# Rows of the maxima moved from SBUF to SBUF in one transfer each, in place of a store to DRAM and a load

## What was changed

In the fast program the DRAM tensors `mrows0` and `mrows1` go. Before, SyncE stored all 16 rows of `m_turned` to DRAM (`keep_rows`), waited for that store, and loaded the rows back into `queries` (`load_kept`: one transfer in layer 0, two in layer 1). Now `send_rows` issues transfers straight from 8 (layer 0) or 4 (layer 1) partitions of `m_turned` to one partition of `queries`, one for each piece `c`, and in layer 1 one for each half of the heads: two transfers a group in layer 0 and four in layer 1. ScalarE's next copy into `m_turned` now waits until these transfers have landed (`m_in`). In layer 0 all of it is issued ahead of the store of the previous group's output; in layer 1 behind that store and ahead of the values.

```diff
@@ -621,7 +621,7 @@
         out_read = sem("out_read")
         stored = [sem(f"stored{i}") for i in range(2)]
         m_whole = sem("m_whole")
-        m_full, m_read, m_kept = sem("m_full"), sem("m_read"), sem("m_kept")
+        m_full, m_read = sem("m_full"), sem("m_read")
         m_in = [sem(f"m_in{i}") for i in range(SLOTS)]
         mask_in = sem("mask_in")
         mask_k_in = sem("mask_k_in")
@@ -629,8 +629,7 @@
         MSTEPS = 4
         CONSTS = 8 if L0 else 9
         FAST_CONSTS = 6
-        M_LOADS = 1 if L0 else 2
-        mrows = scratch[f"mrows{layer}"]
+        M_LOADS = 2 if L0 else 4
         ROW_STEPS = 2 if L0 else 4
         flag = scratch[f"flag{layer}"]
         STORES = 5
@@ -761,23 +760,16 @@
                     v = scratch["v0"][b, :, kb0:, 64 * G:64 * G + 64] if L0 else scratch["v1"][b, :, :, D * G:D * G + D]
                     sp.dma_start(values_in[G % 2][:, kb0:, :], v).then_inc(v_loaded[G % 2], 16)
 
-                def keep_rows(b, G):
+                def send_rows(b, G):
+
+                    n = G % SLOTS
                     sp.wait_ge(m_read, b * NG + G + 1)
-                    sp.nop(nofuse=True)
-                    wait_at_least(sp, m_in[(G - 2) % SLOTS], b, 16 * M_LOADS * (NG // SLOTS), 16 * M_LOADS * ((G - 2) // SLOTS + 1))
-                    sp.dma_start(mrows[G % 2].rearrange("c (j p) -> (c j) p", p=P), m_turned[:]).then_inc(m_kept, 16)
-
-                def load_kept(b, G):
-                    n = G % SLOTS
-                    sp.wait_ge(m_kept, 16 * (b * NG + G + 1))
-                    if L0:
-                        sp.dma_start(queries[n][EXTRA + 1:EXTRA + 3], mrows[G % 2].rearrange("c (j q) -> c j q", q=SQ)).then_inc(m_in[n], 16)
-                    else:
-                        for part in range(2):
-                            r = 64 * part + COMBOS * D
-                            sp.dma_start(queries[n][r:r + 2, 2 * part:2 * part + 2],
-                                         mrows[G % 2, :, 2 * SQ * part:2 * SQ * part + 2 * SQ].rearrange("c (j q) -> c j q", q=SQ))\
-                              .then_inc(m_in[n], 16)
+                    for c in range(2):
+                        for part in range(M_LOADS // 2):
+                            r, heads = (EXTRA + 1, 4) if L0 else (64 * part + COMBOS * D, 2)
+                            j0 = c * NJ + QB * heads * part
+                            sp.dma_start(queries[n][r + c:r + c + 1, heads * part:heads * part + heads, :].rearrange("c j q -> c (j q)"),
+                                         m_turned[j0:j0 + QB * heads, :]).then_inc(m_in[n], 16)
 
                 load(0, 0)
                 load(0, 1)
@@ -785,8 +777,7 @@
                 load_values(0, 0)
                 load(0, 2)
                 load_values(0, 1)
-                keep_rows(0, 0)
-                load_kept(0, 0)
+                send_rows(0, 0)
                 if following:
                     following.load(sp, t, scratch["x_T"])
 
@@ -797,19 +788,15 @@
                         if there(3):
                             load(*at(3))
                         if L0 and there(1):
-                            keep_rows(*at(1))
+                            send_rows(*at(1))
                         if G:
                             store(sp, b, G - 1)
                         elif not first:
                             store(sp, b - 1, NG - 1)
-                        if L0 and there(1):
-                            load_kept(*at(1))
                         if not L0 and there(1):
-                            keep_rows(*at(1))
+                            send_rows(*at(1))
                         if there(2):
                             load_values(*at(2))
-                        if not L0 and there(1):
-                            load_kept(*at(1))
                 for b in range(B):
                     body(b, b == 0, b == B - 1)
                 store(sp, B - 1, NG - 1)
@@ -1230,7 +1217,7 @@
 
                 def maxima_rows(b, G):
                     act.wait_ge(m_full, b * NG + G + 1)
-                    wait_at_least(act, m_kept, b, 16 * NG, 16 * G)
+                    wait_at_least(act, m_in[(G - 1) % SLOTS], b, 16 * M_LOADS * (NG // SLOTS), 16 * M_LOADS * ((G - 1) // SLOTS + 1))
                     nc.scalar.copy(m_turned[:], rows_psum).then_inc(m_read, 1)
 
                 def read_out(b, G):
@@ -1908,8 +1895,6 @@
         "qp0": dram("qp0", (B, G0, COMBOS, D0, 4, SQ), BF16),
         "kp1": dram("kp1", (B, KV1, 3, K1), BF16),
         "qp1": dram("qp1", (B, G1, 3, D1, 4, SQ), BF16),
-        "mrows0": dram("mrows0", (2, 2, 4 * SQ), BF16),
-        "mrows1": dram("mrows1", (2, 2, 4 * SQ), BF16),
         "v0": dram("v0", (B, P, NKB0, H), F32),
         "v1": dram("v1", (B, P, NKB1, KV1), F32),
         "bias0": dram("bias0_rows", (B, K0), BF16),
```

## The computation

```python
# layer 0
q = (latents @ q_w + q_b).reshape(b, k_len, NH, DH)
kv = (h @ kv_w + kv_b).reshape(b, p + k_len, NH, DH, 2)
attn = jnp.einsum('bkhd,bnhd->bhkn', q, kmat) / DH
attn = jnp.where(full_mask[:, None, None, :], attn, -jnp.inf)
attn = jax.nn.softmax(attn.astype(jnp.float32), axis=-1).astype(q.dtype)
attn_out = jnp.einsum('bhkn,bnhd->bkhd', attn, v).reshape(b, k_len, H)
...
# layer 1
scores = jnp.einsum('bkgld,bksd->bkgls', q, k) * scale
scores = scores + encoder_attention_mask[:, :, None, :, :]
attn = jax.nn.softmax(scores, axis=-1)
out = jnp.einsum('bkgls,bksd->bkgld', attn, v)
```

## Baseline

| | |
|---|---|
| time, median of 3 runs | 1848.81 us (1845.68 to 1854.12) |
| time of the profiled execution | 1841.83 us |
| its span | 1840.1 us |
| busy in it: TensorE / VectorE / ScalarE / GpSimd | 1626.7 / 1426.3 / 1268.5 / 246.1 us |
| TensorE busy, 200 to 550 us (attention of layer 0 and the end of the projections) | 303.86 of 350 us |
| TensorE busy, 785 to 1765 us (attention of layer 1) | 932.90 of 980 us |
| mean granted clock of TensorE in these two stretches | 0.93 and 0.99 of full |

### Its profile

The page is one execution under the profiler, slowest core; times in us unless marked ns, Lnnn a source line. Parts: engine busy times, 40 slices in busy tenths (PEclk is TensorE's granted clock), DMA queues, the critical chain, the costliest instruction groups (busy, mean ns, idle before and its releaser), DMA issues. The chain is left out here.

```text
span 1840.1 us, 39004 instructions
## 1 busy us (share of the span) xinstructions
PE 1626.7 (88%) x14676; PEld 694.6 (38%) x14676; DVE 1426.3 (78%) x1690; ACT 1268.5 (69%) x1864; POOL 246.1 (13%) x596
## 2 busy tenths in 40 slices
PE   6999479899986999289999999999999999999966
PEld 5666134444432443023333333333333333333326
DVE  3777556666634665599999999999999999999928
ACT  2333157677763774068888888888888888888870
POOL 2454301111102021300000000000000000000002
PEclk9999589999997999589999999999999999999998
DMA  5998665545511341212211212212122222221101
GB/s 159 276 279 258 165 149 109 116 106 107 116 40 61 124 134 23 55 37 41 41 40 40 42 41 41 41 41 41 42 42 41 42 42 42 42 42 41 32 24 46
DMA packets 227122, 147.27 MB, mean 80 GB/s; under 512 B 160021, under 2 KB 202133, under 8 KB 226918
## 3 DMA queue, kind: packets, MB, share of 16 engines
q1 hardware_dynamic: 219622, 127.05, 28.7%
q0 software_dynamic: 7296, 17.57, 3.2%
HBM read 103.72 MB, written 36.60 MB: 76 GB/s over the span
## 5 line engine op out<-in xcount | busy, mean ns | idle before, releaser
L1228 ACT ACTIVATE a_probs<-a_psum 128x1024 f32<-128x1024 f32 (+2 forms) x1376 | 1050.6, 806 | 228.6 <-PE a_psum L1121 119.2
L1347 DVE TENSOR_REDUCE a_m_two<-a_psum 128x1 f32<-128x1024 f32 (+1 forms) x768 | 829.8, 1108 | 125.3 <-PE a_psum L1083 117.6
L1083 PE MATMUL a_psum<-a_keys,a_queries 48*128 48x512 bf16 (+2 forms) x2560 | 476.4, 339 | 93.1 <-DVE a_m_two L1347 26.3
L1133 PE MATMUL a_psum<-a_probs,a_values 128*32 128x256 f32 (+1 forms) x8192 | 557.8, 387 | 0.1
L1121 PE MATMUL a_psum<-a_queries,a_keys 50*128 50x512 bf16 (+1 forms) x1664 | 413.9, 384 | 14.2 <-ACT a_probs L1228 3.6
L1351 DVE TENSOR_REDUCE a_m_two<-a_psum 128x2 f32<-128x1024 f32 (+1 forms) x320 | 351.4, 1115 | 43.0 <-PE a_psum L1083 43.0
L1133 PEld LDWEIGHTS a_psum<-a_probs,a_values 128*32 128x32 f32 (+1 forms) x8192 | 211.2, 109 | 257.3 <-issue 168.7
L1083 PEld LDWEIGHTS a_psum<-a_keys,a_queries 48*128 48x128 bf16 (+1 forms) x2560 | 144.5, 95 | 296.3 <-DVE a_m_two L1347 94.5
L1121 PEld LDWEIGHTS a_psum<-a_queries,a_keys 50*128 50x128 bf16 (+1 forms) x1664 | 100.8, 94 | 255.1 <-ACT a_probs L1228 178.7
L1117 PE MATMUL a_psum<-a_queries,a_keys 99*128 99x256 bf16 x768 | 127.0, 281 | 35.6 <-DMA a_queries<-mrows 23.4
L905 POOL COPY a_values<-a_values_in 128x104 f32<-128x104 f32 (+1 forms) x96 | 33.3, 347 | 866.8 <-PE a_psum L1133 829.5
(11 more groups left out here) (120 smaller groups left out, 916.6 us busy)
## 6 DMA issues: line engine op xcount, KB each, us to landing
a_keys<-kp SPq DMA_DIRECT2D x768, 26.0 KB
proj_hT<-in_ctxT SPq DMA_DIRECT2D x16, 800.5 KB, 9.2
mid_mask<-in_mask SPq DMA_DIRECT2D x16, 800.5 KB, 4.3
kp<-proj_pc_k SPq DMA_DIRECT2D x32, 288.0 KB, 4.2
a_keys<-kp SPq DMA_DIRECT2D x32, 288.0 KB
v<-proj_vals POOLq DMA_DIRECT2D x8, 768.0 KB, 4.9
a_keys<-kp SPq DMA_DIRECT2D x32, 192.0 KB
a_queries<-qp SPq DMA_DIRECT2D x32, 192.0 KB
```

Source lines behind the costliest of these rows:

```text
L1083: mm = nc.tensor.matmul(max_psum[:, n % 2, i, at:at + keys_n], queries[slot][r0:r1, j, qb * P:(qb + 1) * P], keys[slot][r0:r1, j % KH, k0: ...
L1133: mm = nc.tensor.matmul(out_psum[32 * j:32 * j + 32, :], values[G % 2][0:rows, fast.FIRST // P + kb, j % KH, :], probs_ring[0:rows, 2 * kb ...
L1228: nc.scalar.activation(probs_ring[0:rows, halves[0]:halves[-1] + 1, :], buf[0:rows, 0:len(halves), :], ACT.Exp).then_inc(probs_ready, 1)
L1347: ins = dve.tensor_reduce(m_two[:, G % 2, jq, at:at + 1], buf, AX.XY, ALU.max)
```

## Measured

The kernel now needs 1.6% less time.

The kernel with the change took 1819.63 us (median of 4, 1818.14 to 1821.40), the kernel before on the same chip 1848.43 us (1845.68 to 1854.12). The ratio is 0.9843 with a 95% interval of 0.9821 to 0.9865: 1.6% faster. The profiled executions, which the rest is read from, took 1821.4 and 1841.8 us and their spans are 1819.7 and 1840.1 us, 20.4 us apart. Lines moved up by 13: what was L1117 is L1104, L1121 is L1108, L1228 is L1215, L1234 is L1221.

What follows compares the result with a forecast made beforehand. The prediction took the two attention stages to hold the time, with TensorE's waits for the maxima's rows only in the first; 9 + 1.5 = 10.5 us off 1848.8 gave 1838 us, range 1830 to 1846.

Steps and rivals of the forecast that it cites:

- Nothing to win in layer 1: Second attention stage: no wait for the maxima's rows at its matmuls, so the shorter way can remove nothing there.
- The stores between the two transfers and one landing go, and the waits with them: First attention stage: one landing (1.4 us median) and five output stores leave the way; most of 20 waits (23.4 us) vanish.
- 9 us of the 14.3 us of smaller waits: First attention stage: of 19 smaller waits, 14.3 us together, 9 us won; behind some, ScalarE would hold the matmul next.
- 1.5 us of the large wait of 9.12 us: First attention stage: direct transfer stands behind the same loads, so only about 1.5 us of the largest wait goes.
- SyncE short of time in layer 1: Second attention stage: up to 0.38 us added issue in 64 groups, 24 us, about 1863 us; chance of slower 0.05.

## Afterwards

### Why the prediction was wrong

The main cause of the outcome: in layer 0 the rows of the maxima reached TensorE late in every group, and the change brings them in time, so that a group takes 9.13 us instead of 9.52 in the median (18.4 us over 29 groups), and the last group keeps full clock (4 us more). With TensorE's wait for the rows and the two rows themselves taken out of layer 0 of the kernel before, and no transfer moved, it took 1818.4 us against 1843.4 us: a ratio of 0.9862 (0.9838 to 0.9886) beside the change's 0.9843 (0.9821 to 0.9865), the same gain within the intervals.

- *Nothing to win in layer 1.* Right. With the change in layer 0 alone the kernel took 1819.3 us, and layer 1 lasts 993.0 us before and 994.5 after. Its four transfers a group cost 0.58 us of issue each, more than the 0.25 to 0.38 us that I took from the transfers of before, so that 1.4 us of issue were added a group and not 0.38; SyncE had the time there, as said.
- *The stores between the two transfers and one landing go, and the waits with them.* Right as a mechanism, but I saw it as two gains that add up, and they don't. The direct transfer left behind the stores gave nothing (1842.0 against 1843.4 us), for the landing in DRAM, 1.3 to 3.2 us in layer 0 (median 1.9; the 1.4 that I took is that of both layers), had been hidden behind the issue of the stores. Putting the load ahead of the stores but through DRAM made the kernel 1.4% slower, for SyncE then stands 3.5 us in the median and up to 4.9 waiting for a landing behind the keys' packets. With the keys' loads moved behind the rows as well, the landing took 1.3 us, but then the keys came too late, and the kernel took 1911.7 us. The direct way pays because it needs no wait in SyncE's queue, and this allows the early place.
- *9 us of the 14.3 us of smaller waits.* This is the step that failed: what these waits stood for was worth 22 us, not 9. From the third copy on the profile puts 12.1 us of waits in 17 groups down to the rows, but 29 groups took 18.4 us more than with the rows in time; the last group, with a wait of 1.5 us, lost 4 us. I read one group, whose wait of 0.41 us the profile puts down to ScalarE, as the floor that would remain. It was the rows again: its fill starts 1.66 us after the load's issue, like those of the groups whose wait is put down to the DMA (1.67 us) and to "issue" (1.62 us). So nothing was to be discounted, and the waits under other names were to be added. Had I set each group beside the shortest ones, the 9.36 to 9.4 us that many show, I would still have been short, for these also waited: the floor is 9.13.
- *1.5 us of the large wait of 9.12 us.* Wrong, 0.2 us. Those rows go behind the weights of the middle stage and the loads of the keys: from the issue of the first transfer to the matmul it is 7.3 us through DRAM and 7.1 us directly. With no wait for the rows at all, TensorE stood 8.5 us for the keys instead.
- *The clock* was not in the sum. Behind a wait of 1.50 us in the last group of layer 0 the granted clock was 0.50 from 540 to 544 us; wait and clock together made the 4 us of that group.
- *SyncE short of time in layer 1* (the way to a slower kernel) did not come, since layer 1 took 1.5 us more at most. In layer 0 the same thing did happen when the order was changed without the direct way.

The sum would have been 22 us from 1848.8, or 1827 us. The other 7 us to 1819.6 were not seen in a trace: the profiled execution of the kernel before (1841.8 us) is faster than all four of its runs beside the kernel after (1845.7 to 1854.1, median 1848.4). In 13 and 7 other runs it took 1843.4 and 1843.0 us in the median, and against these the change in layer 0 alone, at 1819.3 us, gains 24 us, close to the 22 of the traces. So part of the 28.8 us measured is that the kernel before was slower in those four runs, which its trace does not show. Two groups of layer 0 at 12.0 us with a granted clock of 0.57 and 0.66 in them in a second trace of it (1841.1 us) show one thing that makes it vary. Whether more of such groups make up those 7 us stays open.

The small landing behind large ones fits what the Trainium skill says in "DMA: Bandwidth & Descriptors", section "Queues, rings and completion order": the semaphore of a transfer is raised by a write that lands only after all earlier writes of that DMA engine. The traces fit this: 1.33 us from the store's issue to the load's with the keys behind it, 2.5 to 4.9 us with the keys just ahead. They don't tell it from the store's own 4 KB having to wait behind the keys' data, and one such store took 3.4 us to land with nothing issued within 3.7 us ahead of it, so the keys are not the only cause there is.

### What to carry to other kernels

When a wait recurs in every period of a pipeline, measure the distance from the suspected producer to the consumer in several periods; if it is constant, the producer very likely ends all of them, whatever names the profile gives, and a run without the wait can settle it. An early transfer is worth its place only if the queue that issues it need not stand still for an earlier landing, so look at what stands just ahead of it in that queue. Before you count a removed hop, look whether it was hidden behind other issues.

### What the runs showed of the hardware

- A store of 4 KB from SBUF to DRAM let the next transfer be issued 1.32 to 1.35 us after it when the keys' loads came behind it, and 2.5 to 4.9 us after it (median 3.6, 27 groups) within 1.1 us behind 774 KB of loads of keys, queries and bias (288 + 192 + 96 + 192 + 6 by the list of issues).
- A direct transfer from 8 (layer 0) or 4 (layer 1) partitions to one takes SyncE 0.67 us (layer 0) or 0.58 us (layer 1) to issue in the median, against 0.32 and 0.38 us for the 16 rows to DRAM and 0.41 and 0.25 us for a load back.
- Small waits cost clock in some groups and not in others: before, a wait of 1.58 us at 500 us left the granted clock at 1.00, while one of 1.50 us at 537 us was followed by 0.50; in the second trace of the same kernel one of 1.39 us at 438 us left it at 1.00, while two of 1.20 us at 467 and 498 us were followed by 0.66 and 0.57. What tells them apart was not tried.
